# Softmax scale moved from the probabilities to the projected output of each head, and TensorE's turns and scores reordered

### Which function is being tuned?

```python
# layer 0: one head of 128, causal
score = where(causal, (Q @ K.T) / sqrt(128), -inf)
x_att = softmax(score, axis=-1) @ V
# layer 1: H = 16 heads, DQK = DV = 64
q = einsum('ntc,hdc->nhtd', x_q, w_q)          # k and v likewise
a = einsum('nhtd,nhsd->nhts', q, k) / sqrt(64)
a = softmax(where(forbidden, -inf, a), axis=3)
y = einsum('nhts,nhsd->nthd', a, v).reshape(n, t, -1)
return y @ w_o
```

### What was edited?

The probabilities are no longer multiplied by the inverse sums. After the values, the scale is applied when the result is added to `resid`: by four `scalar_tensor_tensor` of 128x128 per head (128 queries each) in place of one 128x512 add. In layer 1 the output projection is made for each head by itself, with 64 rows of the array each, into `bank[7]` and `bank[5]`; its weights are read from a staged copy, `stage_wo`. The second head is added at the start of the next VectorE unit, the first at its end. The output projection now stands between the query and key projection and the value projection. In layer 1 the order on TensorE is turn 0, scores 0, turn 1, scores 1, turns 2 and 3, scores 2, turn 4, scores 3; it was turn 0, scores 0, turn 1, scores 1, turn 2, scores 2, turns 3 and 4, scores 3. ScalarE copies group 3 before the exponentials of row 2, and group 4 before those of row 3. The turns wait for the exponentials.

```diff
@@ -112,6 +112,7 @@
         g2_rep, be2_rep = [raw1_all[:, n * E * D:(n + 1) * E * D].rearrange("p (e d) -> p e d", e=E) for n in range(2)]
         shift_rep = raw1_all[:, 2 * E * D:].rearrange("p (e d) -> p e d", e=E)
         wo_w = sb("wo_w", [P, PAIRS, D])
+        stage_wo = sb("stage_wo", [P, D])
         bq_col = sb("bq_col", [P, 1])
         bk_col = sb("bk_col", [P, 1])
         bv_rep = sb("bv_rep", [P, D])
@@ -179,7 +180,7 @@
         raw0 = yT[:, 0:3 * P].rearrange("p (n c) -> p n c", n=3)
         nmax = sb("nmax", [P, 2, QT * 2])
         rsum = sb("rsum", [P, 2, QT * 2])
-        rinv = sb("rinv", [P, 2, QT * 2])
+        rinv = sb("rinv", [P, QT * 2])
 
         warm = sb("warm", [P, 1])
         turnstile = sb("turnstile", [P, 3])
@@ -227,6 +228,7 @@
         s_weights0 = sem("weights0")
         s_out = sem("stored")
         s_stage = sem("pair_staged")
+        s_stage_wo = sem("pair_out_staged")
         s_wlow = sem("pair_low_parts")
         s_xl = sem("xn_low_parts")
         s_dve = sem("dve_step")
@@ -276,7 +278,8 @@
                 self.sm = sem(f"a{n}_masked")
                 self.e = sem(f"a{n}_exp")
                 self.r = sem(f"a{n}_sums_inverted")
-                self.pn = sem(f"a{n}_normalised")
+                if heads == 2:
+                    self.half = sem(f"a{n}_second_head_added")
                 self.t = sem(f"a{n}_turned")
                 self.tc = [sem(f"a{n}_turned_copied{g}") for g in range(self.G)]
                 self.av = sem(f"a{n}_values")
@@ -337,7 +340,7 @@
 
 
 
-        def pe_project(pe, A, u, b, wT, side=None):
+        def pe_project(pe, A, u, b, wT, between=None):
 
             t = slice(b * T, (b + 1) * T)
             wv = wT[:, 2, :] if A.H == 1 else stage_v[:, :]
@@ -355,6 +358,8 @@
                 pe.wait_ge(A.sm, A.H * QT * u)
             to_bank(0).then_inc(A.pq, 1)
             to_bank(1).then_inc(A.pk, 1)
+            if between is not None:
+                between()
             if A.H == 1:
                 pe.wait_ge(A.q, u + 1)
             elif isinstance(u, int) and u == 0:
@@ -399,7 +404,9 @@
         def pe_turn(pe, A, u, par, g):
 
             if g == 0:
-                pe.wait_ge(A.pn, A.H * QT * (u + 1))
+                pe.wait_ge(A.e, A.H * QT * (u + 1))
+            if g == 1 and A.H == 2:
+                pe.wait_ge(A.half, u)
             if g >= 2:
                 pe.wait_ge(A.tc[g - 2], u + 1)
             at = 0
@@ -447,17 +454,26 @@
                                               start=(n == 0), stop=(n == QT - 1), skip_group_check=True)
             mm.then_inc(A.av, 1)
 
-        def pe_out(pe, A, u, p):
+        def pe_out(pe, A, u, staged=None):
+            if staged is not None:
+                pe.wait_ge(s_stage_wo, staged)
             if A.H == 2 and isinstance(u, int) and u == 0:
                 pe.wait_ge(s_lg, 1)
             if isinstance(u, int) and u == 1:
                 pe.wait_ge(L[1].counted, 1)
             pe.wait_ge(A.y, u + 1)
             pe.wait_ge(A.res, u)
+            pe.wait_ge(A.tc[3], u + 1)
             for qt in range(QT):
-                mm = nc.tensor.matmul(bank[7][:, bass.ts(qt, P)], yT[:, bass.ts(qt, P)],
-                                      wo_w[:, bass.ds(p, 1), :].rearrange("p a c -> p (a c)"), start=True, stop=True)
+                for h in range(A.H):
+                    d = slice(h * A.DK, (h + 1) * A.DK)
+                    mm = nc.tensor.matmul(out_bank(A, h)[:, bass.ts(qt, P)], yT[d, bass.ts(qt, P)],
+                                          stage_wo[d, :], start=True, stop=True)
             mm.then_inc(A.o, 1)
+
+        def out_bank(A, h):
+
+            return bank[6] if A.H == 1 else bank[(7, 5)[h]]
 
         def pe_lead(pe, A, u, b, wT, behind=None):
@@ -473,21 +489,46 @@
 
 
             nb = (b + 1) % B
+
+            def out():
+                if callable(before):
+                    before()
+                elif A.H == 2:
+                    pe_out(pe, A, u - 1, before)
+
             if lead:
                 if staged is not None:
                     pe.wait_ge(s_stage, staged)
-                pe_project(pe, A, u + 1, nb, wT)
-            if callable(before):
-                before()
-            elif before is not None:
-                pe_out(pe, A, u - 1, before)
-            for g in range(QT):
+                pe_project(pe, A, u + 1, nb, wT, between=out)
+            else:
+                out()
+
+            def turn(t, then=None):
+                if lead and then is not None:
+                    pe_scores_wait(pe, A, u + 1, then)
+                pe_turn(pe, A, u, b % 2, t)
+
+            def scores(*rows):
+                for qt in rows if lead else ():
+                    pe_scores(pe, A, u + 1, nb % 2, qt)
+
+            if A.H == 1:
+                for g in range(QT - 1):
+                    turn(g, then=g)
+                    scores(g)
                 if lead:
-                    pe_scores_wait(pe, A, u + 1, g)
-                for t in range(g, A.G if g == QT - 1 else min(g + 1, A.G)):
-                    pe_turn(pe, A, u, b % 2, t)
-                if lead:
-                    pe_scores(pe, A, u + 1, nb % 2, g)
+                    pe_scores_wait(pe, A, u + 1, QT - 1)
+                scores(QT - 1)
+            else:
+                turn(0, then=0)
+                scores(0)
+                turn(1)
+                scores(1)
+                turn(2, then=2)
+                turn(3)
+                scores(2)
+                turn(4, then=3)
+                scores(3)
             if while_copied is not None:
                 while_copied()
             pe_values(pe, A, u, b % 2, lead)
@@ -528,12 +569,12 @@
                 ins = nc.scalar.activation(dst, src, ACT.Copy)
             ins.then_inc(s_stage, 1)
 
-        def act_unit(act, A, u, b, lead=True, stage_next=None):
+        def act_unit(act, A, u, b, lead=True, stage_next=None, stage_out=None):
 
             nb = (b + 1) % B
             if lead:
                 act_qk(act, A, u + 1, nb % 2)
-            by_act = ((), (1,), (), (3, 4)) if A.H == 2 else ((), (1,), (), ())
+            by_act = ((), (1,), (3,), (4,)) if A.H == 2 else ((), (1,), (), ())
             for g in range(QT):
                 for t in by_act[g]:
                     act_copy_turned(act, A, u, t)
@@ -546,6 +587,11 @@
                 act.wait_ge(A.av, u + 1)
                 act.wait_ge(A.o, u)
                 nc.scalar.activation(yT[:, :], bank[6][:, :], ACT.Copy).then_inc(A.y, 1)
+                if stage_out is not None:
+                    if isinstance(u, int) and u == 0:
+                        act.wait_ge(s_wo, 16)
+                    nc.scalar.activation(stage_wo[:, :], wo_w[:, bass.ds(stage_out, 1), :].rearrange("p a c -> p (a c)"),
+                                         ACT.Copy).then_inc(s_stage_wo, 1)
 
 
         def dve_v(dve, A, u, par):
@@ -570,47 +616,55 @@
                 nc.vector.tensor_tensor_reduce(sm[:, qt % 2, h, 0:n], scores_at(qt, h), maskw[:, T - n:T], A.scale, 3e38,
                                                ALU.add, ALU.min, nmax[:, par, c:c + 1]).then_inc(A.sm, 1)
 
-        def dve_norm(dve, A, u, par, qt):
-            n = (qt + 1) * P
-            dve.wait_ge(A.e, A.H * (QT * u + qt + 1))
-            c = 2 * qt
-            nc.vector.reciprocal(rinv[:, par, c:c + A.H], rsum[:, par, c:c + A.H]).then_inc(A.r, 1)
-            dve.wait_ge(A.r, QT * u + qt + 1)
-            for h in range(A.H):
-                v = pr[:, par, h, q_off(qt):q_off(qt) + n]
-                nc.vector.tensor_scalar(v, v, rinv[:, par, c + h:c + h + 1], None, ALU.mult).then_inc(A.pn, 1)
+        def dve_inverse(dve, A, u, par):
+
+            dve.wait_ge(A.e, A.H * QT * (u + 1))
+            dve.wait_ge(A.res, u)
+            heads = slice(0, QT * 2, 2 // A.H)
+            nc.vector.reciprocal(rinv[:, heads], rsum[:, par, heads]).then_inc(A.r, 1)
 
         def dve_copy_turned(dve, A, u, g):
             dve.wait_ge(A.t, A.G * u + g + 1)
             dve.wait_ge(A.av, u)
             copy_turned(A, g, nc.vector.tensor_copy).then_inc(A.tc[g], 1)
 
+        def dve_add_head(dve, A, u, b, h):
+
+            dve.wait_ge(A.r, u + 1)
+            for qt in range(QT):
+                t = resid[:, b * QT + qt, :]
+                ins = nc.vector.scalar_tensor_tensor(t, out_bank(A, h)[:, bass.ts(qt, P)], rinv[:, 2 * qt + h:2 * qt + h + 1], t,
+                                                     ALU.mult, ALU.add)
+            return ins
+
+        def dve_add_second(dve, A, u, b):
+
+            dve.wait_ge(A.o, u + 1)
+            dve_add_head(dve, A, u, b, 1).then_inc(A.half, 1)
+
         def dve_add(dve, A, u, b):
-            dve.wait_ge(A.av if A.H == 1 else A.o, u + 1)
+            dve.wait_ge(A.av if A.H == 1 else A.half, u + 1)
             if A.H == 1 and b >= MIX_BEHIND:
                 dve.wait_ge(s_mix0, b + 1)
-            t = resid[:, b * QT:(b + 1) * QT, :]
```

(41 more changed lines are left out.)

### Where does the old version spend its time?

One profiled execution on the slowest core, in us unless ns is written; L12 is line 12 of the kernel. 1 busy time (PEld: TensorE's weight loads), 2 busy tenths in 40 slices (PEclk: granted clock), 3 DMA queues, 4 the chain that ended last, 5 costly groups with the idle time before them and its releaser, 6 DMA issues.

```text
span 699.3 us, 15938 instructions
## 1 busy us (share of the span) xinstructions
PE 647.5 (93%) x4460; PEld 424.4 (61%) x4461; DVE 520.4 (74%) x1900; ACT 412.2 (59%) x1131; POOL 196.2 (28%) x317
## 2 busy tenths in 40 slices
PE   4999999997798999999999799999889999999996
PEld 2666777666464656565656366767656555656563
DVE  5564554488658898888888788888868888787885
ACT  4433434355436666767666566666666767676754
POOL 1053000086100037700000036666667790000000
PEclk9999999999989999999999999999999999999999
DMA  9981111014720001100000011111111100000011
GB/s 294 289 238 46 39 46 45 23 43 133 307 62 1 2 20 51 55 8 0 0 0 0 14 36 49 49 48 49 34 36 50 53 0 0 0 0 0 2 31 31
DMA packets 47856, 38.21 MB, mean 55 GB/s; under 512 B 4867, under 2 KB 41539, under 8 KB 47686
## 3 DMA queue, kind: packets, MB, share of 16 engines
q1 hardware_dynamic: 44310, 31.20, 14.8%
q0 software_dynamic: 3072, 6.30, 3.0%
q10 hardware_dynamic: 432, 0.20, 0.1%
HBM read 25.35 MB, written 12.33 MB: 54 GB/s over the span
## 4 chain that ended last, share of the span: by engine, by line
PE 57%; DVE 19%; issue 10%; ACT 7%; POOL 3%; DMA 2%; DVEq 2%; ACTq 0%; SPq 0%; POOLq 0%
PE bank L445 9%; PE bank L395 7%; PE bank L349 7%; PE bank L408 7%; PE bank L368 4%; DVE sm L992 4%; PE bank L458 4%; PE bank L674 3%; DVE prT L423 3%; ACT sm L944 3%; PE bank L661 3%; ACT pr L515 2%; PE bank L659 2%; DVE hst L970 2%; PE bank L688 2%
## 5 line engine op out<-in xcount | busy, mean ns | idle before, releaser
L515 ACT ACTIVATE pr<-sm,nmax 128x128 f32<-128x128 f32 (+3 forms) x272 | 150.0, 553 | 124.7 <-DVE nmax L570 124.2
L570 DVE CUSTOM_DVE_ANT_0 sm<-bank,maskw 128x128 f32<-128x128 f32 (+3 forms) x272 | 122.3, 486 | 11.7 <-issue 8.2
L408 PE MATMUL bank<-ident,pr 128*128 128x128 f32 x680 | 109.6, 287 | 17.1 <-DVE prT L423 6.9
L408 PEld LDWEIGHTS bank<-ident,pr 128*128 128x128 f32 x680 | 74.8, 143 | 62.4 <-DVE nmax L570 34.4
L581 DVE TENSOR_SCALAR pr<-pr,rinv 128x128 f32<-128x128 f32 (+3 forms) x272 | 98.1, 400 | 5.1
L395 PE MATMUL bank<-kT,qT 64*64 64x128 f32 (+3 forms) x1024 | 100.1, 462 | 0.0
L445 PE MATMUL bank<-prT,vv 128*64 128x128 f32 (+3 forms) x512 | 76.0, 439 | 0.0
L674 PE MATMUL bank<-wreg,hT 128*128 x496 | 69.5, 283 | 3.4 <-DVE moe_rows L1002 2.8
L445 PEld LDWEIGHTS bank<-prT,vv 128*64 128x64 f32 x512 | 35.4, 136 | 51.9 <-issue 47.4
L674 PEld LDWEIGHTS bank<-wreg,hT 128*128 128x128 f32 x496 | 60.1, 191 | 8.3 <-issue 5.2
L521 ACT ACTIVATE prT<-bank 128x512 f32<-128x512 f32 x100 | 54.7, 577 | 5.5 <-PE bank L408 5.5
(11 more groups left out here) (199 smaller groups left out, 1126.7 us busy)
## 6 DMA issues: line engine op xcount, KB each, us to landing
moe_rows<-sorted SPq DMA_DIRECT2D x62, 64.0 KB, 1.7
made<-moe_rows SPq DMA_DIRECT2D x62, 64.0 KB, 1.6
sorted<-zeros SPq DMA_DIRECT2D x1, 2560.0 KB, 16.2
wreg<-in_L_ffn_W_dram SPq DMA_DIRECT2D x1, 2048.0 KB, 10.3
wreg<-in_L_ffn_b_dram SPq DMA_DIRECT2D x1, 2048.0 KB, 14.8
wreg<-in_L_ffn_w_gate_dram SPq DMA_DIRECT2D x1, 1792.0 KB, 8.9
wreg<-in_L_ffn_w_up_dram SPq DMA_DIRECT2D x1, 1792.0 KB, 13.2
wreg<-in_L_ffn_w_down_dram SPq DMA_DIRECT2D x7, 256.0 KB, 7.5
```

What stands on the lines that cost most here:

```text
L408: mm = nc.tensor.transpose(bank[4 + g % 2][:, at:at + P], pr[:, par, h, q_off(qt) + kt * P:q_off(qt) + (kt + 1) * P], ident[:, :])
L515: nc.scalar.activation(pr[:, par, h, q_off(qt):q_off(qt) + n], sm[:, qt % 2, h, 0:n], ACT.Exp, bias=nmax[:, par, c:c + 1], scale=-1.0, acc ...
L570: nc.vector.tensor_tensor_reduce(sm[:, qt % 2, h, 0:n], scores_at(qt, h), maskw[:, T - n:T], A.scale, 3e38, ALU.add, ALU.min, nmax[:, par, ...
```

### How long did it take before?

| | before |
| --- | --- |
| median of 3 runs | 698.56 us |
| lowest to highest | 697.85 to 700.13 us |
| profiled execution, its time | 701.06 us |
| profiled execution, its span | 699.3 us |
| granted TensorE clock, mean | 0.985 |
| TensorE products busy | 647.5 us (93%) |
| TensorE weight loads busy | 424.4 us (61%) |
| VectorE busy | 520.4 us (74%) |
| ScalarE busy | 412.2 us (59%) |
| GpSimd busy | 196.2 us (28%) |

### Faster or slower?

New time over old: 1.0281, so slower.

The changed kernel takes 719.39 us (715.34 to 720.72, 4 runs) against 698.56 us: slower, ratio 1.0281, 95% interval 1.0244 to 1.0319. Its profiled execution spans 718.3 us against 699.3 us.

A forecast was written before the change was run, and what follows sets the result against it. The prediction took TensorE to bound layer 1's 32 units; 698.6 + 8 (out projection) + 2 (turn 3's wait) - 4 (layer 0) + 1 (tail) = 705.6, given as 705 us, range 689 to 719.

The forecast's parts named there:

- TensorE bounds the units of layer 1: Layer 1's 32 units: TensorE is the bound, busy 86.57 of 90 us between 560 and 650 us; VectorE about 81%.
- a lighter VectorE gives back only TensorE's waits before turns: Layer 1: VectorE gains about 1.5 us a unit, but only waits of 0.4 us a unit can become time, 13 us at most.
- the chain runs through TensorE nearly without a break: Layer 1, kernel before: the chain was said to run through TensorE nearly without a break, 11.9 us a unit.
- The 11.9 us read from one out projection to the next: Layer 1, kernel before: unit time read from one output projection at 607.18 us to the next at 619.08 us.
- The out projection per head costs a part of the double price: Layer 1 output projection: eight half-depth products for four (0.89 us) partly overlap, costing 0.25 us a unit, 8 us.
- The new order asks for turn 3 sooner than ScalarE's copy of turn 1 comes: Layer 1: turn 3's wait for that copy eats what the lighter VectorE frees and 0.05 us a unit more, +2 us.
- the copy slip behind the four small adds: Layer 1: VectorE reaches the first mask later, behind four multiply-adds, so ScalarE's copy of turn 1 slips; no size of its own.
- Layer 0 gives back 4 us: Layer 0, VectorE as full as TensorE: about 1 us given back in each of four units, -4 us.
- The tail costs 1 us: End of the kernel: two rounds of small adds in place of one, +1 us.

### Why the time went up by more than was forecast

The main cause is the new order on TensorE together with the place of one copy on ScalarE. Turn 3 now follows turn 2 directly and needs the PSUM bank that turn 1 filled. ScalarE empties that bank only after the two exponentials of the next unit's row 0, and once in four units after the staging of weights too. TensorE waits 0.41 us in the usual unit and 1.13 us in each fourth. With the old order put back alone, the changed kernel took 695.33 us instead of 719.39 us; with the new order kept and that copy put ahead of the exponentials, 695.13 us. Either one edit turns a loss of 21 us into a gain of 5. The new order put alone into the kernel before took 713.06 us against 700.44 us.

The second cause is the out projection made per head, 8.3 us: with one product per 128 queries in place of two the changed kernel took 711.12 us.

The steps of the prediction:

- TensorE bounds the units of layer 1, and a lighter VectorE gives back only TensorE's waits before turns, at most 0.4 us a unit, 13 us in all. Right in size: with TensorE's old order and a single out product a usual unit takes 11.14 us in place of 11.61, a little more than the 0.4 us, and the kernel 687.86 us against 699.76 us, 12 us less. The moved out projection and ScalarE's new order of copies are in this number too. That the chain runs through TensorE nearly without a break was wrong: in the kernel before it left TensorE for VectorE from 610.44 to 612.58 us (mask of row 1, scaling, copy of turn 2), and alike in the other usual units. The 11.9 us read from one out projection to the next are one longer unit; the usual one is 11.61 us.
- The out projection per head costs a part of the double price, 0.25 us a unit or 8 us. The size came out: with one product in its place the changed kernel took 711.12 us, 8.3 us less, and a usual unit 0.25 us less. That is in part luck. With TensorE's old order, where it waits for nothing, the difference is 0.36 us (11.50 against 11.14 us), and only half of it lies in the projection, 1.09 us instead of 0.89; the value projection behind it also takes 1.09 instead of 0.89, which was not forecast. The sixteen records of half depth took 1.16 us against 1.06 us for the eight of full depth before. The Trainium skill, "TensorE: Matmul & The Clock Gate", Part 3: Packing small matmuls, says that products on distinct row groups run concurrently; by that rule the trace agrees. The Trainium skill, "TensorEngine Tiling (Array Packing)", Key Properties, says that a change of tiling mode drains the engine; the value projection's 0.20 us fits that, but no run here isolates it.
- The new order asks for turn 3 sooner than ScalarE's copy of turn 1 comes; that wait should eat what the lighter VectorE frees and 0.05 us a unit more, 2 us. This is the step that failed, in its size. The mechanism and even the copy were named. The rows gave a wait of only 0.2 us (turn 2 ended at 610.96 us, the copy at 611.15 us). The term stood at +2 us; with -4 for layer 0 and +1 for the tail, the forecast for everything but the doubled products was 1 us below the kernel before. The changed kernel with one product instead of two took 711.12 us against 700.44, 10.7 us above it, and a usual unit was 0.27 us longer (11.88 against 11.61 us), not 0.05. Against the old order the new one costs 0.63 us a unit, 0.41 of it wait and 0.16 from turns 3 and 4 no longer running back to back (1.02 us as a pair, 0.59 us each alone); the lost pair was in no term. Over the whole kernel the order cost 24 us (719.39 against 695.33 us): the gain of 12 us and about 12 us more. The forecast also had the copy slip behind the four small adds. Against the turns it did not: with the new order alone in the kernel before, which has no small adds, turn 3 waited the same 0.41 us.
- One unit in four was left out of the sum. The staging of the next pair's weights (0.9 us on ScalarE) stands ahead of the same copy. Before, scores 2 covered all but 0.42 us of that, and the unit still took 11.61 us. Now the staging lengthens seven units by 0.72 us each, 5.0 us, which went when the staging was moved behind the copy.
- Layer 0 gives back 4 us. Not seen: the first of layer 1's value copies comes at 209.5 to 215.0 us in the six profiles with this layer 0, and at 213.1 and 213.4 us in the two without. In its first units VectorE now waits 1.44 us for the value products ahead of its adds, in place of the multiplies, and the step from one unit to the next is unchanged (9.28 us, 9.31 before). VectorE's high busy share in that stretch was not its limit. In the last unit there is even a loss. TensorE's waits before the turns were 1.52 and 0.77 us and became one of 3.12 us; between 168 and 176 us the granted clock was 0.56 to 0.59, near the lower level of 1.2 GHz, where it was 1.00 before, and the value products took 4.35 us instead of 2.47. All six profiles with this layer 0 show it (4.10 to 4.41 us), and neither of the two without (2.47 us). Before, then after:

```profile
170.04 2.47 PE L435 MATMUL bank<-vv,prT 128*128 128x128 f32 x20
```

```profile
169.44 0.69 PE L415 MATMUL bank<-ident,pr 128*128 128x128 f32 x2 [3.12 <-DVE prT L430]
...
171.21 4.35 PE L442 MATMUL bank<-vv,prT 128*128 128x128 f32 x20
```

- The tail costs 1 us. Nearly right: from the last value copy to the end 6.9 us against 5.3. Eight small adds took 2.29 us where one of 0.69 us stood.

The sum for a usual unit, each step against the run that lacks it: 11.61 us, less 0.47 for the lighter VectorE and what moved with it, plus 0.36 for the products per head, plus 0.63 for the order, gives 12.13 us. The steps do not add up in another sequence: with the new order in place the lighter VectorE is worth next to nothing (711.12 against 713.06 us), and the products cost 0.25 us.

### What carries over to other kernels?

When a change moves an operation earlier on the bounding engine, list what frees each of its buffers and look at what the freeing engine has ahead of that in its own program; the wait is the copy's end minus the new start, and rare work in that queue (here one staging in four units) counts in full. An engine that is idle for 42% of the time, as ScalarE is here, can still set the pace by the order in which it works: moving one copy ahead of two exponentials was worth 24 us. Do the order of the work and the amount of work as separate changes: here the lighter VectorE, with what moved beside it, was worth 12 us, and the order that came with it left 2 us of this.

### What did the runs show of the hardware?

Two groups of four transposes issued back to back took 1.02 us of the chain, and 0.59 us each when score products, on quarters of the array, stood between them. The group behind the value projection, which uses the full array, took 0.44 us. So each group that followed score products took about 0.15 us longer; that the change of tile size is the cause is an argument that no run isolates. Eight half-depth products on the two halves of the rows took 1.09 us and four of full depth 0.89 us, not twice as much for the double number, but the next full-depth group also became 0.20 us longer (1.09 against 0.89 us). In the last unit of layer 0 the granted clock fell to 0.56 behind a TensorE wait of 3.12 us, and stayed at 1.00 where the waits were 1.52 and 0.77 us with work between them.
